# GpSimd beside DVE in the first pixel split, and a k-contiguous buffer between two transforms

## The chip, the cores and the metric

One core of a Trainium2 chip runs the whole program. The metric is the device time of one execution in microseconds. Engines are named as the profile names them: PE (TensorE matmul) with PEld (its weight load), DVE (VectorE), ACT (ScalarE), POOL (GpSimd), SP (SyncE, which issues the DMAs here).

## What is computed

The program is a chain of a Fourier operator on images and of attention and expert blocks on tokens. The change touches the operator alone, which is this, cut to what matters (64 images of 64 x 64 pixels with three channels, width 32, four layers, 12 x 12 modes kept in each of two corners):

```python
h = layer_norm(x @ fc0_w + fc0_b, ln0_g, ln0_b)          # per pixel, 3 -> 32 channels
for i in range(LAYERS):
    x_ft = jnp.fft.rfft2(h)                              # along w, then along h
    out_ft[:, :, :M1, :M2] = einsum('bixy,ioxy->boxy', x_ft[:, :, :M1, :M2], w1)
    out_ft[:, :, -M1:, :M2] = einsum('bixy,ioxy->boxy', x_ft[:, :, -M1:, :M2], w2)
    x1 = jnp.fft.irfft2(out_ft)
    x2 = conv_w[i] applied to the channels of h, + conv_b[i]
    h = layer_norm(x1 + x2, ln_g[i], ln_b[i])            # gelu except in the last layer
h = gelu(gelu(h @ fc1_w + fc1_b) @ fc2_w + fc2_b) @ fc3_w + fc3_b
```

What follows it (a global attention, two expert blocks, a head attention, with layer norms between them) is the same before and after.

## The kernel before

Sixteen images are one octet; a Fori loop runs over four octets, and inside it another over the layers. An octet lies in SBUF as four tiles of 128 partitions (4 images x 32 channels) x 4096 pixels: Z holds the activations, ZW their transpose, in which also the pixels land and several intermediate results lie. The norm goes through 32 chunks of 512.

**The pixel split.** The pixels come as float32 rows that the host has laid out several times over. `split_pixels` (L656 to L672) makes three bf16 parts of them in stacked partitions so that the first matmul (L393) can run in bf16: for each chunk CAST on all rows (L666), subtract on rows 64 and up (L668), CAST, subtract on rows 96 and up, CAST. Each of the five waits for the one ahead of it by the semaphore pix_step; the last adds one to pix_split. DVE does all of it. For the octets after the first it is interleaved with the MLP of the octet ahead; for the first octet the loop at L727 runs ahead of everything else. A tile is begun when its pixels are in (pix_in) and the tile ahead is done, since the bf16 parts are written over the raw pixels of other tiles. PE's first matmul waits for all 32 chunks.

**GpSimd.** Its one job in the operator is L371: once in each layer, when the layer's weights have landed (weights_in), it multiplies half of them by a sign. PE's mix waits for that (weights_signed).

**The transforms.** After a norm, DVE turns Z into ZW in 32 x 32 blocks (L633). PE transforms along w (`along_w`, L405): for each side (two tiles) and group (16 channels) the result of one image is one PSUM bank with 32 rows of h and 16 channels. `keep_u` (L682) transposes it into U in 32 x 32 blocks, sixteen times a layer, four of them (i = 0 to 3) at the end of the norm and twelve in `layer_step`. U lies in columns 0 to 31 of ZW's 64-word rows, one row for each (image, k). PE transforms along h (`along_h`, L423) out of U, half the ky modes at a time, into PSUM as (k c); DVE transposes that into MB (L701), sixteen times a layer, and counts pairs of them in v_kept. PE's mix with the weights (L463) waits for v_kept 6 of 8 for its first part, 8 of 8 for its second. What comes behind it (L323, L711, L478, L329, L499, L597, L717) goes back to pixels. SR is the norm's buffer, ten slots of 512: squares in slots 0 to 4 (SQ), inverse roots in 5 to 9 (RS).

The order of each engine's work is written out by hand, with semaphores. The lines on which the steps rest:

```python
U = [lane[:, 128 * o:128 * o + 128, 0:32].rearrange("p (i k) c -> p i c k", k=32) for o in range(SIDES)]
# keep_u
frm = PS[:, BANKS[group][img], :].rearrange("p (h c) -> p c h", h=32)
dve.transpose(U[side][:, img, KEPT_CH * group:KEPT_CH * (group + 1), :], frm).then_inc(u_kept, 1)
# along_h
frm = U[side][rows, img, :, k0:k0 + 2 * HALF_KY - 1:2].rearrange("p c k -> p k c")
# layer_step, L701
frm = PS[:, BANKS[half][2 * pair + g], 0:2 * HALF_KY * CH].rearrange("p (b k c) -> p b k c", b=2, c=CH)
kept = dve.transpose(MB[:, HALF_KY * half:HALF_KY * (half + 1), b0:b0 + 2, :].rearrange("p k b x -> p b k x"), frm)
```

Of the kernel before, what the change touches and what calls it, by code (L numbers as in the profile page):

```python
# [11 lines left out]
ALU = mybir.AluOpType  # L12
# [3 lines left out]
P = 128  # L16
BATCH, SIDE, CH = 64, 64, 32
# [4 lines left out]
TILES = OCT // TILE_IMG  # L22
PAIR = 2
SIDES = TILES // PAIR
N_OCT = BATCH // OCT
NORMS = LAYERS + 1
CHUNK = 512
CHUNKS = PIX // CHUNK
# [192 lines left out]
def operator(nc, din, hid, prm, tab, fc0c, fc1g, n_oct=N_OCT):  # L221
# [4 lines left out]
    with ExitStack() as ctx:  # L226
# [7 lines left out]
        SR = sb("SR", [P, 2 * YB, CHUNK])  # L234
        SQ, RS = SR[:, 0:YB, :], SR[:, YB:2 * YB, :]
        HALF_KY = MODES // 2
# [2 lines left out]

        zw = ZW[:, :, :].rearrange("p t n -> p (t n)")  # L240
        lane = zw.rearrange("p (r l) -> p r l", l=64)
        U = [lane[:, 128 * o:128 * o + 128, 0:32].rearrange("p (i k) c -> p i c k", k=32) for o in range(SIDES)]
        MB = lane[:, 0:MODES * OCT, 32:64].rearrange("p (k b) x -> p k b x", b=OCT)
        Y = [a.rearrange("p (y b) x -> p y b x", b=OCT) for a in (lane[:, 0:96, 0:32], lane[:, 96:192, 32:64])]
        YT = [YT0[:, :, :, :], SR[:, 0:6, :].rearrange("p a n -> p (a n)").rearrange("p (y b x) -> p y b x", b=OCT, x=32)]
# [7 lines left out]
        PIXELS = [late[:, 0:PIX], late[:, 3 * PIX:4 * PIX], late[:, 2 * PIX:3 * PIX],  # L253
                  YT0[:, :, :, :].rearrange("p y b x -> p (y b x)").bitcast(BF16)[:, 0:PIX]]
        OUT = Z[:, :, :].rearrange("p t (a o n) -> p t a o n", o=2, n=CHUNK)[:, :, :, 0, :]
        PS = ctx.enter_context(nc.psum_tensor("PS", [P, 8, CHUNK], F32))
        psf = PS[:, :, :].rearrange("p a n -> p (a n)")
        (pix_in_0, pix_in_1, pix_in_2, pix_in_3, pix_step, pix_split, weights_in, weights_signed, prepared, octet_free, out_free, vecs_ready, conv_ready, y_done, sq_done, var_done, root_done,
         half_square_done, scaled, corrected, norm_done, z_done, turned, u_mm, u_kept, v_mm, v_kept, mix_mm, passed,
         mix_kept, mix_kept_other, y_turned, t_mm, t_kept, t_kept_other, tt_mm, tt_kept_even, tt_kept_odd,  # L260
         fc1_mm, fc1_act, fc2_mm, fc2_act, fc3_mm, fc3_kept, out_sent, text_sent) = (sem(n) for n in (
             "pix_in_0 pix_in_1 pix_in_2 pix_in_3 pix_step pix_split weights_in weights_signed prepared octet_free out_free vecs_ready conv_ready y_done sq_done var_done root_done "
             "half_square_done scaled corrected norm_done z_done turned u_mm u_kept v_mm v_kept mix_mm passed "
             "mix_kept mix_kept_other y_turned t_mm t_kept t_kept_other tt_mm tt_kept_even tt_kept_odd "
             "fc1_mm fc1_act fc2_mm fc2_act fc3_mm fc3_kept out_sent text_sent").split())
        pix_in = (pix_in_0, pix_in_1, pix_in_2, pix_in_3)
        NCH = TILES * CHUNKS
        SPLIT_AT = lambda i: max(0, i - 8) * NCH // (NCH - 8)
        NM = TILES * CHUNKS
        NO = NM // 2  # L270
# [95 lines left out]
        @block.gpsimd  # L366
        def _(pool):

            with pool.Fori(0, n_oct * LAYERS) as it:
                pool.wait_ge(weights_in, it * 16 + 16)  # L370
                pool.tensor_tensor(WS[:, :, 0:CH], WS[:, :, 0:CH], t("sign").unsqueeze(2).broadcast_to([P, MODES * MODES, CH]), ALU.mult).then_inc(weights_signed, 1)  # L371

        @block.tensor
        def _(pe):
# [21 lines left out]
            def layer_step(it, n):  # L396
# [12 lines left out]
                def along_h(side, half):  # L409
                    for img in range(TILE_IMG):  # L410
                        if img % 2 == 0:
                            if side == 0:
                                pe.wait_ge(u_kept, it * 16 + 8 + 4 * half + img + 2)
                            else:
                                pe.wait_ge(v_kept, it * 8 + 2 * half + img // 2 + 1)
                            pe.sem_inc(passed, 1)
                        for ri in range(2):
                            for g in range(PAIR):
                                rows = slice(SIDE * g, SIDE * g + SIDE)
                                bank, at = BANKS[half][2 * (img // 2) + g], HALF_KY * CH * (img % 2)  # L420
                                k0 = 2 * HALF_KY * half + ri
                                frm = U[side][rows, img, :, k0:k0 + 2 * HALF_KY - 1:2].rearrange("p c k -> p k c")
                                mm = pe.matmul(PS[:, bank, at:at + HALF_KY * CH], t(f"fh{ri}")[rows, :], frm, start=(ri == 0), stop=(ri == 1))  # L423
                        if img % 2 == 1:
                            mm.then_inc(v_mm, 1)
# [199 lines left out]
        def _(dve):  # L625
            def norm(n, it=None):


                def turn(k):
                    dve.wait_ge(z_done, it * HALVES + k + 1)  # L630
                    if k >= HALVES // 2:
                        dve.wait_ge(y_done, (n + 1) * NCH)
                    dve.transpose(half_of(ZWT, k), half_of(ZT, k)).then_inc(turned, 1)  # L633

                for c in range(NCH + 1):
                    if c < NCH:
                        dve.wait_ge(root_done, n * NCH + c + 1)
                        dve.scalar_tensor_tensor(out=pixels(ZT, c), in0=of_bank(PS[:, c % YB, :]), scalar=vecs[:, 0:1],  # L638
                                                 in1=of_bank(RS[:, c % YB, :]), op0=ALU.add, op1=ALU.mult).then_inc(scaled, 1)
                        dve.wait_ge(half_square_done, n * NCH + c + 1)  # L640
                        dve.scalar_tensor_tensor(out=SQ[:, c % YB, :], in0=PS[:, YB + c % VB, :], scalar=LN_EPS,  # L641
                                                 in1=SQ[:, c % YB, :], op0=ALU.add, op1=ALU.mult).then_inc(corrected, 1)
                    if c >= 1:
                        v = c - 1
                        dve.wait_ge(corrected, n * NCH + v + 1)
                        z = pixels(ZT, v)
                        dve.scalar_tensor_tensor(out=z, in0=of_bank(SQ[:, v % YB, :]), scalar=1.5, in1=z, op0=ALU.subtract, op1=ALU.mult).then_inc(norm_done, 1)  # L647
                    if c == NCH and it is not None:
                        for i in range(4):
                            keep_u(it, i)  # L650
                    for k in range(HALVES):
                        if TURN_AT[k] == c and it is not None:
                            turn(k)
# [35 lines left out]
            def layer_step(it, n, layer, last):  # L689
# [4 lines left out]
                for side in range(SIDES):  # L694
                    for half in range(2):
                        for pair in range(TILE_IMG // 2):
                            dve.wait_ge(v_mm, it * 8 + 4 * side + 2 * half + pair + 1)
                            for g in range(PAIR):
                                frm = PS[:, BANKS[half][2 * pair + g], 0:2 * HALF_KY * CH].rearrange("p (b k c) -> p b k c", b=2, c=CH)
                                b0 = TILE_IMG * (PAIR * side + g) + 2 * pair  # L700
                                kept = dve.transpose(MB[:, HALF_KY * half:HALF_KY * (half + 1), b0:b0 + 2, :].rearrange("p k b x -> p b k x"), frm)  # L701
                            kept.then_inc(v_kept, 1)
# [22 lines left out]
            dve.memset(epsb[:, 0:1], LN_EPS)  # L725
            dve.memset(epsb[:, 1:2], 0.0).then_inc(prepared, 1)
            for i in range(NCH):  # L727
                split_pixels(0, i)
            with dve.Fori(0, n_oct) as octet:
                take_vecs(octet * NORMS, None)  # L730
                dve.wait_ge(out_free, octet + 1)
# [1086 lines left out]
```

## Time and profile before

| | us |
|---|---|
| median of 3 runs | 5884.48 (5876.71 to 5885.25) |
| the profiled execution, its own time | 5900.01 |
| its span | 5898.2 |
| start until the first pixel matmul | 124.5 |
| a layer of the first octet, from mix to mix (232.00 to 396.84) | 164.8 |

A timeline row reads: start, duration of the row in us, engine, line, operation, output <- input, count, and in brackets how long the engine had been idle and what ended that. Rows with x2 or more are merged: their duration runs from the first one's start to the last one's end. In the start DVE is busy 96.5 of 124.5 us, and PE waits; in a layer PE is busy nearly throughout except where it waits for transposes, and in the norm, where DVE, ACT and PE pass chunks on. The operator ends with the last L722 at 3588 us, the token blocks take the rest.

### The profile page before, as it was taken

To read this page: it belongs to the slowest core of one execution; us is meant where nothing else is said; L and a number is where in the kernel's file an instruction comes from. 1 tells how busy PE (TensorE), PEld (TensorE's weight loads), DVE (VectorE), ACT (ScalarE), POOL (GpSimd) and SP (SyncE) were. 2 spreads that over 40 slices of the span, in tenths; PEclk is the share of its full clock that TensorE was granted. 3 is DMA by queue.
4 is the path that set the end of the run, shared out by engine and by line. 5 is a ranking of instruction groups with operands and counts; after the bars stand their busy time and mean duration, and the time that the engine had idled before them with its cause. 6 is when DMAs were issued, how large, how long until landed. Compare 5 with 4: busy or idle time off the path is not lost. (4 is left out here: it accounts for less than half of the span.)

```text
span 5898.2 us, 120639 instructions
## 1 busy us (share of the span) xinstructions
PE 4890.0 (83%) x48958; PEld 2897.4 (49%) x48958; DVE 3429.5 (58%) x4681; ACT 3497.3 (59%) x5936; POOL 137.0 (2%) x21
## 2 busy tenths in 40 slices
PE   1888898888897898897898894999999993687686
PEld 0577762677752677752777741333333332265322
DVE  7877759777759777769777765000000005567555
ACT  1656667555677555578555574666666662354343
POOL 0000000000000000000000000000000000000000
PEclk9899899898998998998999997999999996899899
DMA  2000010000010000010000011000000000030000
GB/s 104 33 33 33 1 58 35 33 33 33 1 58 35 33 34 33 1 58 35 33 33 33 1 59 38 1 1 1 2 1 1 1 1 1 3 33 4 1 1 16
DMA packets 46366, 140.96 MB, mean 24 GB/s; under 512 B 38032, under 2 KB 40272, under 8 KB 41040
## 3 DMA queue, kind: packets, MB, share of 16 engines
q1 hardware_dynamic: 45840, 133.08, 6.3%
q8 instruction: 436, 7.14, 0.5%
q14 instruction: 90, 0.74, 0.0%
HBM read 127.36 MB, written 6.98 MB: 23 GB/s over the span
## 5 line engine op out<-in xcount | busy, mean ns | idle before, releaser
L1082 ACT ACTIVATE E<-att_ps 128x512 f32<-128x512 f32 x1278 | 750.3, 593 | 383.7 <-PE att_ps L1033 383.5
L513 PE MATMUL PS<-Z,conv_now 128*128 128x128 f32 x4096 | 805.2, 278 | 13.4 <-DVE Z L638 13.4
L387 PE MATMUL PS<-SR,tab 128*128 128x512 f32 x1280 | 701.6, 635 | 125.9 <-ACT SR L575 96.9
L514 PE MATMUL PS<-tab,ZW 96*128 96x128 f32 x4096 | 803.7, 278 | 0.0
L513 PEld LDWEIGHTS PS<-Z,conv_now 128*128 128x128 f32 x4096 | 666.6, 194 | 253.1 <-issue 217.7
L1033 PE MATMUL att_ps<-queries,XP 64*64 64x512 f32 x5112 | 732.5, 600 | 34.6 <-issue 32.2
L1045 PE MATMUL att_ps<-E,XB 64*64 64x512 f32 x5112 | 728.4, 608 | 18.6 <-ACT E L1082 12.0
L638 DVE SCALAR_TENSOR_TENSOR Z<-PS,vecs_now,SR 128x512 f32<-128x512 f32 x640 | 478.4, 747 | 411.7 <-ACT SR L579 411.7
L514 PEld LDWEIGHTS PS<-tab,ZW 96*128 96x128 f32 x4096 | 632.6, 194 | 0.0
L575 ACT ACTIVATE SR<-PS,vecs_now 128x512 f32<-128x512 f32 x640 | 435.6, 682 | 214.9 <-PE PS L514 191.7
L1097 DVE COPY sums_feature<-att_ps 128x512 f32<-128x512 f32 x18 | 12.4, 691 | 940.0 <-PE att_ps L1045 940.0
L579 ACT ACTIVATE SR<-PS,epsb 128x512 f32<-128x512 f32 x640 | 437.3, 683 | 78.5 <-PE PS L387 78.1
L581 ACT ACTIVATE SR<-SR,epsb 128x512 f32<-128x512 f32 x640 | 462.1, 722 | 20.8
L647 DVE SCALAR_TENSOR_TENSOR Z<-SR,Z 128x512 f32<-128x512 f32 x640 | 454.3, 712 | 0.0
L641 DVE SCALAR_TENSOR_TENSOR SR<-PS,SR 128x512 f32<-128x512 f32 x640 | 440.6, 688 | 1.4
L1033 PEld LDWEIGHTS att_ps<-queries,XP 64*64 64x64 f32 x5112 | 252.4, 135 | 346.2 <-issue 330.0
L1045 PEld LDWEIGHTS att_ps<-E,XB 64*64 64x64 f32 x5112 | 175.8, 133 | 444.9 <-issue 439.8
L405 PE MATMUL PS<-ZW,tab 32*32 32x512 f32 x4096 | 216.1, 880 | 199.9 <-DVE ZW L633 135.6
L323 ACT COPY ZW<-PS 128x384 f32<-128x384 f32 x64 | 51.5, 929 | 514.3 <-PE PS L463 514.3
L387 PEld LDWEIGHTS PS<-SR,tab 128*128 128x128 f32 x1280 | 209.3, 200 | 199.2 <-ACT SR L575 171.3
L633 DVE STREAM_TRANSPOSE ZW<-Z 128x2048 f32<-128x2048 f32 x128 | 283.6, 2271 | 28.2 <-ACT Z L567 28.2
L608 ACT ACTIVATE SR<-PS,prm 128x1024 f32<-128x1024 f32 x256 | 271.2, 1111 | 20.4 <-PE PS L529 20.4
(251 smaller groups left out, 6923.2 us busy)
## 6 DMA issues: line engine op xcount, KB each, us to landing
WS<-in_spec SPq DMA_DIRECT2D x16, 4608.0 KB, 14.6
ZW<-in_pix SPq DMA_DIRECT2D x20, 2048.0 KB, 15.3
tpr<-in_tokprm SPq DMA_DIRECT2D x1, 2939.0 KB, 9.5
att<-XP SPq DMA_DIRECT2D x9, 256.0 KB, 3.9
mha_v<-att SPq DMA_DIRECT2D x8, 288.0 KB, 8.6
result<-H SPq DMA_DIRECT2D x1, 2240.0 KB, 12.0
hid<-in_txt SPq DMA_DIRECT2D x4, 308.0 KB, 3.9
hid<-Z SPq DMA_DIRECT2D x64, 16.0 KB
```

The lines of the kernel that those rows point to most:

```text
L387: pe.matmul(PS[:, YB + v % VB, :], t("mean"), SQ[:, v % YB, :], start=True, stop=True).then_inc(var_done, 1)
L513: pe.matmul(block, conv[:, :], pixels(ZT, c)[:, HBLK * k:HBLK * k + HBLK, :], start=True, stop=False)
L514: mm = pe.matmul(block, TT[0:HBLK * KRI, g, 4 * j + k, :], table, start=False, stop=True)
L575: act.activation(SQ[:, c % YB, :], PS[:, c % YB, :], ACT.Square, bias=vecs[:, 0:1]).then_inc(sq_done, 1)
L579: act.activation(RS[:, v % YB, :], PS[:, YB + v % VB, :], ACT.Abs_reciprocal_sqrt, bias=epsb[:, 0:1]).then_inc(root_done, 1)
L581: act.activation(SQ[:, v % YB, :], RS[:, v % YB, :], ACT.Square, bias=epsb[:, 1:2], scale=0.5 ** 0.5).then_inc(half_square_done, 1)
L638: dve.scalar_tensor_tensor(out=pixels(ZT, c), in0=of_bank(PS[:, c % YB, :]), scalar=vecs[:, 0:1], in1=of_bank(RS[:, c % YB, :]), op0=ALU.a ...
L641: dve.scalar_tensor_tensor(out=SQ[:, c % YB, :], in0=PS[:, YB + c % VB, :], scalar=LN_EPS, in1=SQ[:, c % YB, :], op0=ALU.add, op1=ALU.mult ...
L647: dve.scalar_tensor_tensor(out=z, in0=of_bank(SQ[:, v % YB, :]), scalar=1.5, in1=z, op0=ALU.subtract, op1=ALU.mult).then_inc(norm_done, 1)
L1033: mm = pe.matmul(ps[H2 * side:H2 * side + H2, j % 4, :], XF[r:r + H2, at:at + H2], Q[r:r + H2, half, :], start=True, stop=True)
L1045: mm = pe.matmul(ps[to:to + H2, 4 + 2 * half + r, :], X[rows, j, :], E[rows, j % 4, :], start=(p == 0), stop=(j >= NJ - 2))
L1082: act.activation(E[:, j % 4, :], ps[:, j % 4, :], ACT.Exp, accum_out=SUM[:, j, bass.ds(n, 1)]).then_inc(weighed, 1)
```

## The change

Three things, in one diff.

1. In the first octet, of every eight chunks of a tile DVE splits the first five and GpSimd the last three, with the same five operations and semaphores of its own (pool_step, pool_split). DVE then waits for each of GpSimd's chunks and adds to pix_step and pix_split in its place. GpSimd begins a tile's part when the tile's pixels are in and the tile ahead is done. The sign multiplications come behind its share of the split.
2. U of side 0 lies in SR's first eight slots, (image, channel, k) with k contiguous; U of side 1 in columns 0 to 31 of the first 128 rows of ZW, one row for each (image, channel), k contiguous. along_h reads it with c outside and k inside, every second word of k, so its result in PSUM is (c k), and L701 reads that with a step of six words.
3. Since U's first side takes the place of SQ and RS, DVE waits for its own last L647 (norm_done) ahead of the four keep_u at the norm's end.

```diff
-        U = [lane[:, 128 * o:128 * o + 128, 0:32].rearrange("p (i k) c -> p i c k", k=32) for o in range(SIDES)]
+        U = [SR[:, 0:8, :].rearrange("p a n -> p (a n)").rearrange("p (i c k) -> p i c k", c=CH, k=32),
+             lane[:, 0:128, 0:32].rearrange("p (i c) k -> p i c k", c=CH)]
...
+        DVE_SPLITS = 5
...
         @block.gpsimd
         def _(pool):
 
+            count = 0
+            for i in range(NCH):
+                g, j = TILES - 1 - i // CHUNKS, i % CHUNKS
+                if j < DVE_SPLITS:
+                    continue
+                if j == DVE_SPLITS:
+                    pool.wait_ge(pix_in[g], 16)
+                    if i >= CHUNKS:
+                        pool.wait_ge(pix_split, CHUNKS * (i // CHUNKS))
+                raw, to = ZWT[g][:, CHUNK * j:CHUNK * (j + 1)], PIXELS[g][:, CHUNK * j:CHUNK * (j + 1)]
+                for k in range(5):
+                    r = slice((0, 64, 64, 96, 96)[k], P)
+                    if k % 2 == 0:
+                        part = pool.tensor_copy(to[r, :], raw[r, :])
+                    else:
+                        part = pool.tensor_tensor(raw[r, :], raw[r, :], to[r, :], ALU.subtract)
+                    if k < 4:
+                        count += 1
+                        part.then_inc(pool_step, 1)
+                        pool.wait_ge(pool_step, count)
+                    else:
+                        part.then_inc(pool_split, 1)
+                        pool.wait_ge(pool_split, count // 4)
+
             with pool.Fori(0, n_oct * LAYERS) as it:
...
-                                frm = U[side][rows, img, :, k0:k0 + 2 * HALF_KY - 1:2].rearrange("p c k -> p k c")
+                                frm = U[side][rows, img, :, k0:k0 + 2 * HALF_KY - 1:2]
...
                     if c == NCH and it is not None:
+                        dve.wait_ge(norm_done, (n + 1) * NCH)
                         for i in range(4):
                             keep_u(it, i)
...
-                                frm = PS[:, BANKS[half][2 * pair + g], 0:2 * HALF_KY * CH].rearrange("p (b k c) -> p b k c", b=2, c=CH)
+                                frm = PS[:, BANKS[half][2 * pair + g], 0:2 * HALF_KY * CH].rearrange("p (b c k) -> p b k c", b=2, c=CH)
...
             for i in range(NCH):
-                split_pixels(0, i)
+                if i % CHUNKS < DVE_SPLITS:
+                    split_pixels(0, i)
+                else:
+                    dve.wait_ge(pool_split, (i // CHUNKS) * (CHUNKS - DVE_SPLITS) + i % CHUNKS - DVE_SPLITS + 1)
+                    dve.sem_inc(pix_step, 4)
+                    dve.sem_inc(pix_split, 1)
```

What stands on GpSimd between the program's start and the sign multiplication, before:

```order
L366 UNCONDITIONAL_BRANCH [waits barrier_Pool_Activation_PE_DVE_SP_gather]
L369 UNCONDITIONAL_BRANCH
L369 ISA
L371 ISA
L371 TENSOR_TENSOR WS<-WS,tab 128x144x32 [waits weights_in]
```

The same place after, the last chunk of its twelve and the multiplication (YT and ZW are the two buffers in which pixels and parts lie, WS the weights):

```order
L384 CAST ZW<-ZW 128x512 [waits pool_split]
L386 TENSOR_TENSOR ZW<-ZW 64x512 [waits pool_step]
L384 CAST ZW<-ZW 64x512 [waits pool_step]
L386 TENSOR_TENSOR ZW<-ZW 32x512 [waits pool_step]
L384 CAST ZW<-ZW 32x512 [waits pool_step]
L395 UNCONDITIONAL_BRANCH [waits pool_split]
L395 ISA
L397 TENSOR_TENSOR WS<-WS,tab 128x144x32 [waits weights_in]
```

Sixty instructions (twelve chunks of five) now stand ahead of the multiplication. On DVE, at the end of the first tile and the beginning of the second, before, where the eighth chunk's last CAST is followed by the next tile:

```order
L666 CAST YT<-ZW 128x512
L668 TENSOR_TENSOR ZW<-ZW,YT 64x512 [waits pix_step]
L666 CAST YT<-ZW 64x512 [waits pix_step]
L668 TENSOR_TENSOR ZW<-ZW,YT 32x512 [waits pix_step]
L666 CAST YT<-ZW 32x512 [waits pix_step]
L666 CAST ZW<-ZW 128x512 [waits pix_split,pix_in_2]
```

and after, where it is the fifth chunk's:

```order
L693 CAST YT<-ZW 128x512
L695 TENSOR_TENSOR ZW<-ZW,YT 64x512 [waits pix_step]
L693 CAST YT<-ZW 64x512 [waits pix_step]
L695 TENSOR_TENSOR ZW<-ZW,YT 32x512 [waits pix_step]
L693 CAST YT<-ZW 32x512 [waits pix_step]
L693 CAST ZW<-ZW 128x512 [waits pool_split,pix_split,pix_in_2]
```

The next tile's first CAST gains the wait for GpSimd's three chunks (pool_split). On DVE at the end of a norm, before:

```order
L647 SCALAR_TENSOR_TENSOR Z<-SR,Z 128x16x32 [waits corrected] x2
L685 ISA
L687 STREAM_TRANSPOSE ZW<-PS 128x16x32 [waits u_mm]
L687 STREAM_TRANSPOSE ZW<-PS 128x16x32 x3
L630 REGISTER_ALU
```

and after (L673 is L647 of before, L714 is L687):

```order
L673 SCALAR_TENSOR_TENSOR Z<-SR,Z 128x16x32 [waits corrected] x2
L675 ISA
L712 ISA [waits norm_done]
L714 STREAM_TRANSPOSE SR<-PS 128x512 [waits u_mm]
L714 STREAM_TRANSPOSE SR<-PS 128x512 x3
```

The four transposes stand where they stood; they write SR in one run of 512 words, and a wait for norm_done stands ahead of them.

## Rows read from the trace of the kernel before

**Rows 1.** The page: busy time, share of the span, instructions of each engine.

```profile
PE 4890.0 (83%) x48958; PEld 2897.4 (49%) x48958; DVE 3429.5 (58%) x4681; ACT 3497.3 (59%) x5936; POOL 137.0 (2%) x21
```

**Rows 2.** Timeline of the start, DVE's pixel split: start us, duration us, engine, line.

```profile
26.06 0.43 DVE L666 CAST YT<-ZW 128x512 bf16<-128x512 f32 x1 [12.73 <-DMA ZW<-in_pix]
26.52 0.69 DVE L668 TENSOR_TENSOR ZW<-ZW,YT 64x512 f32<-64x512 f32 x1
...
28.43 0.88 DVE L666 CAST YT<-ZW 32x512 bf16<-32x512 f32 x2
...
51.49 8.43 DVE L666 CAST ZW<-ZW 32x512 bf16<-32x512 f32 x2
51.68 7.96 POOL L371 TENSOR_TENSOR WS<-WS,tab 128x4608 f32<-128x4608 f32 x1 [51.23 <-DMA WS<-in_spec]
...
124.06 0.42 DVE L666 CAST ZW<-ZW 32x512 bf16<-32x512 f32 x1
...
124.53 0.13 PEld L393 LDWEIGHTS PS<-ZW,fc_parts 128*128 128x128 bf16 x2 [115.87 <-DVE ZW L666]
...
133.22 0.68 DVE L647 SCALAR_TENSOR_TENSOR Z<-SR,Z 128x512 f32<-128x512 f32 x1
```

**Rows 3.** Timeline, DVE and POOL: mid-layer at 255, the second octet's first norm at 1001.

```profile
255.72 7.87 POOL L371 TENSOR_TENSOR WS<-WS,tab 128x4608 f32<-128x4608 f32 x1 [196.08 <-DMA WS<-in_spec]
...
1001.52 0.68 DVE L647 SCALAR_TENSOR_TENSOR Z<-SR,Z 128x512 f32<-128x512 f32 x1
1001.63 8.30 POOL L371 TENSOR_TENSOR WS<-WS,tab 128x4608 f32<-128x4608 f32 x1 [408.37 <-DMA WS<-in_spec]
...
1002.13 0.74 DVE L638 SCALAR_TENSOR_TENSOR Z<-PS,vecs_now,SR 128x512 f32<-128x512 f32 x1
...
1003.43 7.05 DVE L647 SCALAR_TENSOR_TENSOR Z<-SR,Z 128x512 f32<-128x512 f32 x1
```

**Rows 4.** Groups by line on POOL: line, operation, shapes, count | busy us, mean ns.

```profile
L371 POOL TENSOR_TENSOR WS<-WS,tab 128x4608 f32<-128x4608 f32 x16 | 126.9, 7929 | 3071.3 <-DMA WS<-in_spec 3071.3
L1562 POOL TENSOR_TENSOR H<-H,tpr 128x4608 f32<-128x4608 f32 x1 | 10.0, 9955 | 1957.8 <-POOLq L968 1957.8
```

**Rows 5.** Timeline of the first layer's transforms, from the norm's end to the mix.

```profile
200.66 3.64 DVE L687 STREAM_TRANSPOSE ZW<-PS 128x512 f32<-128x512 f32 x4
...
216.84 4.08 PE L405 MATMUL PS<-ZW,tab 32*32 32x512 f32 x64 [1.67 <-DVE ZW L687]
...
220.85 11.22 PE L423 MATMUL PS<-ZW,tab 64*128 64x192 f32 x128
...
224.67 4.70 DVE L701 STREAM_TRANSPOSE ZW<-PS 128x384 f32<-128x384 f32 x10
...
232.00 8.78 PE L463 MATMUL PS<-ZW,WS 128*64 128x32 f32 x288
```

**Rows 6.** Durations of one instruction by line: count, ns min/median/max; L717 by group (mean).

```profile
L687 DVE STREAM_TRANSPOSE ZW<-PS x256: 982/1002/1096, 200.7 to 3323.0; 128x512 f32<-128x512 f32 x128
L701 DVE STREAM_TRANSPOSE ZW<-PS x256: 520/540/596, 224.7 to 3331.9; 128x384 f32<-128x384 f32 x128
L323 DVE COPY ZW<-PS x32: 784/1002/1028, 236.6 to 3341.0; 128x384 f32<-128x384 f32 x32
L329 DVE COPY ZW<-PS x64: 1070/1100/1119, 245.9 to 3351.1; 128x768 f32<-128x768 f32 x64
...
L717 DVE COPY ZW<-PS 96x512 f32<-96x512 f32 x128 | 87.6, 684 | 117.0 <-PE PS L499 117.0
```

**Rows 7.** Timelines of two other layers: first L701 and the mix.

```profile
389.85 5.63 DVE L701 STREAM_TRANSPOSE ZW<-PS 128x384 f32<-128x384 f32 x12
...
396.84 3.38 PE L463 MATMUL PS<-ZW,WS 128*64 128x32 f32 x103
...
1091.29 4.79 DVE L701 STREAM_TRANSPOSE ZW<-PS 128x384 f32<-128x384 f32 x10
...
1098.82 9.68 PE L463 MATMUL PS<-ZW,WS 128*64 128x32 f32 x288
```

## What is predicted

> **What bounds the kernel now.** I read the page's busy times first: PE 83%, DVE 58%, ACT 59%, POOL 2% of the span [rows 1]. Averages don't say which engine ends a stage, so I went to the timelines of the two places that the change touches.
>
> *The start.* PE's first pixel matmul waits 115.9 us for DVE's split, and DVE works through it without a gap: each 512-pixel chunk is three CASTs of 0.42 us and two TENSOR_TENSORs of 0.69, five chained instructions in 2.82 us (from one chunk's first CAST at 26.06 to the next one's, 0.45 behind the start of the pair at 28.43) [rows 2]. The 32 chunks run from 26.06 to 124.48, 98.4 us. One thing in it is not split work: at 51.68 GpSimd starts the sign multiplication of the first weights, 7.96 us, and the CAST that DVE issues then ends 0.28 us after it, 7.5 us late [rows 2]. Without that stall the split is 90.9 us, all of it on the path.
>
> *A layer, sixteen times.* Behind the norm DVE and PE hand each other four tiles at a time. L687 (keep_u) turns a 128x512 PSUM bank into U; PE's second along_w waits 1.67 us for four of these; along_h (L423) then runs 11.2 us unbroken, and DVE follows with sixteen L701 transposes. The mix (L463) needs twelve of them. It starts at 232.00, when along_h ends, and the twelfth L701 is through at 224.67 + 12 x 0.47 = 230.3 (ten in 4.70 us) [rows 5]. So PE sets the start of the mix, and DVE has 1.7 us to spare.
>
> **The change, part by part.** The sum is made against the profiled execution, 5900.0 us; that one was 15.5 above the median of 5884.5, and I carry differences over to the median.
>
> *1. Split on two engines.* DVE keeps five chunks of each tile, GpSimd gets three. Beside one another that would be 5 x 2.82 = 14.1 us a tile in place of 22.6. But four rows of a later octet show what the two do to each other [rows 3]. While POOL's TENSOR_TENSOR runs, DVE's L638 (one operand in PSUM) takes its 0.74 as ever; L647, both operands in SBUF, takes 7.05 in place of 0.68 and ends 0.55 behind POOL's end. POOL, issued 0.11 into an L647, took 8.30 in place of the 7.93 of its group [rows 4], so it began about 0.4 later, near that L647's end. The CAST at 51.49 was stopped likewise. Every DVE instruction of the split is either such a CAST or a TENSOR_TENSOR with both operands in SBUF. I therefore let the two engines take turns.
>
> A turn behind a POOL instruction leaves DVE 0.55 us for a TENSOR_TENSOR and 0.28 for a CAST; POOL gets back in about 0.14 early (L647 ended at 1002.20, POOL's delay of 0.43 against the undelayed 7.87 of most of its rows puts its start at 1002.06). So a turn adds 0.41 or 0.14, and a chunk's five turns 2 x 0.41 + 3 x 0.14 = 1.24. POOL's own prices: its two-input op took 7.93 us, and in another stage 9.96, for 4608 elements [rows 4], so 512 cost 0.88 to 1.11; I take 1.15, the full-width second operand of the dearer row plus a little for the issue. No row has a CAST on POOL; half of the cheap row, 0.44, and the whole of the dear one, 1.11, are its ends, and with one input in place of two I take 0.6, nearer the low one. A chunk is 3 x 0.6 + 2 x 1.15 = 4.1 (3.1 to 5.6). A tile: fifteen turns, 3 x 1.24 + 3 x 4.1 = 16.0, then ten DVE instructions alone, 5.64, together 21.6. Four tiles: 86.6 against 90.9, between 75 and 105. The weights' multiplication now stands behind POOL's split. If POOL is done first it stops DVE's last chunks for the same 7.5 us; if POOL is last it hides, since the first L647 comes 8.7 us behind the last CAST [rows 2]. With turns, POOL's fifteen end before DVE's twenty-five, so I keep the stall. **Term 1: -4 us, between -24 and +15.**
>
> On this a rule of the Trainium skill ("SBUF — State Buffer", "Who interferes with whom") can be set beside rows 3: DVE and GpSimd share a pair of ports, held by one of them for a whole instruction, and what contends is a DVE op in a two-port mode or with two SBUF inputs. By that rule POOL's CASTs exclude DVE as its TENSOR_TENSOR does, which no row here shows; if they did not, the sum would lose up to 4 x 9 x 0.6 = 22 us.
>
> *2. U contiguous in k.* The count of instructions and their order stay. keep_u now writes runs of 512 (side 0) or 32 (side 1) where it wrote single words 256 bytes apart, and still reads its bank in steps of 64 bytes. along_h's output comes out as (c k), so L701, which read runs of 32, now reads single words 24 bytes apart. What does a strided PSUM read cost? DVE's L323 reads 64-byte steps and writes runs of twelve: at its quickest 0.784 us for 384 elements, where L701 with runs takes 0.540 for the same 384. L687 takes 1.002 for 512, where the plain copy L717 takes 0.684. Both surcharges are 0.62 to 0.64 ns an element [rows 6]. The copy has no strided write and yet pays the full surcharge, so I put L687's on its read, which stays, and give L701 the surcharge it did not have: 0.47 + 0.245 = 0.715 us a transpose. Twelve: 8.65 us from L701's start. From 224.67 that is 233.3 against the mix at 232.00, +1.3; from 389.85, 398.5 against 396.84, +1.7; from 1091.29, 1099.9 against 1098.82, +1.1 [rows 5, 7]. Mean 1.4; sixteen layers, **term 2: +23 us.** What lies behind the mix starts that much later, and nothing there has slack: mix, copies and T are one chain. Ends: 0 if steps of 24 bytes read freely; with the slower L323 rows (1.028, 0.49 more) 12 x 0.96 = 11.5 from L701's start, +4.3 a layer, +68.
>
> *3. The rest.* keep_u's four tiles at the norm's end wait for DVE's own last L647, since U's first side now lies in SR; behind DVE stand the turns (L633) and PE's next along_w. In the first layer L687 started at 200.66 with no gap behind L647, so this can cost 0.1 us there; elsewhere DVE waits for PE at that place. Zero. along_h's operand changes from runs of 32 words to words 8 bytes apart. PE takes 11.22 us for 128 of these, 0.46 ns a column; the mix, whose columns lie 64 and 256 bytes apart, passes 288 in 8.78 us, 0.95 ns a column [rows 5]. From nothing to 12 us a layer, then; I take zero, as the step grows to two words only.
>
> Sum: -4 + 23 = +19, that is 5919 for the profiled execution and 5903.5, +0.32%, for the median.
>
> **Rivals.**
> - *The write was L687's limit.* Then contiguous runs bring it to L717's pace, 0.32 us less each. Eight lie ahead of along_h, on the path (PE's 1.67 us wait goes), four more ahead of L701: the mix is due at 232.0 - 2.5 = 229.5 from along_h and 233.4 - 3.8 = 229.6 from L701. -2.4 a layer, -38, and with term 1 5842. For it: L329, which writes pairs 96 bytes apart from a plain read, takes 1.100 us for 768, where the slope from L701 to L717 (0.144 for 128 more) would give 0.97: writes cost something too [rows 6]. Against it: L323. It decides from 0.1 us a transpose on, where twelve of them make up the 1.4. A rule of the Trainium skill stands by it ("Advanced Engine Details and Errata", "Memory Cachelines"): SBUF wants at least two hits in a 16-byte line, which keep_u's writes did not give and now do. The same section wants PSUM read in adjacent pairs, which is the forecast's side.
> - *Steps of 24 bytes read freely, and L687 stays:* term 1 alone, 5880.
> - *GpSimd does work beside DVE*, so that the first part does what it says: 56.4 us in place of 90.9, the stall hidden, -42; with term 2 5866. Rows 3 speak against it.
> - *PE reads U slower:* a tenth of that range is 1.2 us a layer, +19 on top, 5922 and up.
>
> **How the numbers follow.** Chances: forecast 0.55, write-limited 0.22, free read 0.12, side by side 0.05, PE 0.06. About 0.2% (12 us) is what a measurement here can tell from no change. The forecast's spread, -24 to +15 on one term, 0 to +68 on the other, puts 0.40 of it slower, 0.13 within, 0.02 faster; the free read 0.08 within and 0.04 faster; side by side 0.03 faster, 0.02 within; write-limited is faster, PE slower. Together slower 0.46, within 0.23, faster 0.31. The range reaches from just below the write-limited case, 5838, to 5930: forecast and PE up to +45. Its own range for the forecast is 5880 to 5930.
>
> **What would show it.** Start: DVE and POOL instructions of the split stretched to their own time plus the other's, the first pixel matmul between 100 and 140 us, the 8 us multiplication still in DVE's way. Layer: L687's successor at 0.95 to 1.0 us, L701's at 0.75 to 0.8 in place of 0.54, the mix waiting for DVE by 1 to 2 us, where it started with along_h's end. The forecast is wrong if the first of these falls below 0.9, if the second stays under 0.6, or if along_h takes more than 11.5 us.

## The result, and the profile after

The changed kernel takes 5848.95 us (median of six runs, 5843.3 to 5851.7), the kernel before 5883.89 beside it (5876.71 to 5887.97): a ratio of 0.9941, 95% interval 0.9928 to 0.9953. That is 34.9 us faster, where +19 was forecast. The page's busy times of after answer to [rows 1]:

```profile
PE 4879.0 (83%) x48958; PEld 2895.3 (49%) x48958; DVE 3365.2 (58%) x4621; ACT 3499.9 (60%) x5936; POOL 197.0 (3%) x81
```

POOL took on sixty instructions and 60 us. DVE lost 64 us in all, less than the 256 x 0.33 = 84 that its keep_u alone lost (below), so the split did not make DVE's time shorter. The timeline of the start shows why (it answers to [rows 2]; L693 and L695 are L666 and L668 of before, L384 and L386 their like on GpSimd, L397 is the sign multiplication):

```profile
26.27 0.98 DVE L695 TENSOR_TENSOR ZW<-ZW,YT 64x512 f32<-64x512 f32 x1
26.79 1.47 POOL L386 TENSOR_TENSOR ZW<-ZW,YT 64x512 f32<-64x512 f32 x1
27.28 1.26 DVE L693 CAST YT<-ZW 64x512 bf16<-64x512 f32 x1
28.33 0.69 POOL L384 CAST YT<-ZW 64x512 bf16<-64x512 f32 x1
...
31.66 0.98 DVE L695 TENSOR_TENSOR ZW<-ZW,YT 64x512 f32<-64x512 f32 x1
...
107.69 8.85 DVE L693 CAST ZW<-ZW 32x512 bf16<-32x512 f32 x2
108.39 7.87 POOL L397 TENSOR_TENSOR WS<-WS,tab 128x4608 f32<-128x4608 f32 x1 [0.26 <-POOL ZW L384]
...
121.89 1.46 PE L419 MATMUL PS<-ZW,fc_parts 128*128 128x512 bf16 x3 [112.84 <-DVEq L760]
```

The two engines take turns. One chunk of DVE and one of GpSimd together last from the first subtract at 26.27 to the next chunk's at 31.66, 5.39 us, where DVE alone needs 2.82 for one [rows 2]. The multiplication of 7.87 us starts as soon as GpSimd is done with its share, and the pair of CASTs that it meets lasts 8.85 us in place of 0.88. PE starts at 121.89, 2.6 us earlier than at 124.53.

The gain lies in the layers. The first layer's transforms, which answer to [rows 5] (L714 is keep_u, L431 along_w, L449 along_h, L728 the transpose that was L701, L489 the mix, L504 what PE does behind it):

```profile
198.47 2.51 DVE L714 STREAM_TRANSPOSE SR<-PS 128x512 f32<-128x512 f32 x4
...
212.49 2.81 PE L431 MATMUL PS<-ZW,tab 32*32 32x512 f32 x64 [0.57 <-DVE SR L714]
215.23 6.02 PE L449 MATMUL PS<-SR,tab 64*128 64x192 f32 x64
...
221.09 5.64 PE L449 MATMUL PS<-ZW,tab 64*128 64x192 f32 x64
...
225.41 1.05 DVE L728 STREAM_TRANSPOSE ZW<-PS 128x384 f32<-128x384 f32 x2 [0.32 <-PE PS L449]
...
226.66 8.82 PE L489 MATMUL PS<-ZW,WS 128*64 128x32 f32 x288
235.40 5.62 PE L504 MATMUL PS<-tab,YT 128*128 128x128 f32 x48
240.87 4.41 PE L504 MATMUL PS<-tab,SR 128*128 128x128 f32 x38
...
388.98 8.82 PE L489 MATMUL PS<-ZW,WS 128*64 128x32 f32 x288
```

Four keep_u last 2.51 us, where they took 3.64. PE's wait for the next four fell from 1.67 us to 0.57, and DVE now waits for PE in side 1's half of its L728, 0.32 us a pair. From the first keep_u to the mix it is 226.66 - 198.47 = 28.2 us; before, 232.00 - 200.66 = 31.3. From this mix to the next layer's it is 162.3, where it was 164.8.

The waits are not all of it. Over the whole run PE's along_w looks like this, before (L405) and after (L431): matmuls, busy us and mean ns, and PE's idle time ahead of them with what ended most of it.

```profile
L405 PE MATMUL PS<-ZW,tab 32*32 32x512 f32 x4096 | 216.1, 880 | 199.9 <-DVE ZW L633 135.6
L431 PE MATMUL PS<-ZW,tab 32*32 32x512 f32 x4096 | 206.2, 843 | 166.4 <-DVE ZW L659 119.7
```

PE's idle time fell by 33.5 us, 2.1 a layer: behind the four keep_u at the norm's end, which now let DVE's turn (L633, L659 of after) begin sooner, and behind the next four. And the same 4096 matmuls became 9.9 us shorter, 0.6 a layer. That goes with PE's granted clock. In the first layer of before it was 0.50, the lower of its two levels (1.2 GHz), during the third piece of along_w (216.84 to 220.85, behind waits of 6.78, 2.37 and 1.67 us) and for 1.15 us of along_h, and 1.00 (2.4 GHz) from 222.00 on. In after, behind waits of 5.93, 2.36 and 0.57, it was 0.51 from 212.49 to 213.50 and 1.00 from there, in the middle of that piece, which so took 2.74 us to along_h's start in place of 4.01. How early the clock rises differs from layer to layer. The durations, which answer to [rows 6] (count: ns min/median/max):

```profile
L714 DVE STREAM_TRANSPOSE SR<-PS x128: 671/675/722, 198.5 to 3266.9; 128x512 f32<-128x512 f32 x128
L728 DVE STREAM_TRANSPOSE ZW<-PS x256: 540/541/589, 217.9 to 3283.8; 128x384 f32<-128x384 f32 x128
L384 POOL CAST ZW<-ZW x27: 611/692/959, 47.9 to 107.2; 128x512 bf16<-128x512 f32 x9, 64x512 bf16<-64x512 f32 x9, 32x512 bf16<-32x512 f32 x9
L386 POOL TENSOR_TENSOR ZW<-ZW x18: 1209/1217/1485, 48.8 to 105.9; 64x512 f32<-64x512 f32 x9, 32x512 f32<-32x512 f32 x9
L449 PE MATMUL PS<-SR,tab x1024: 335/337/495, 215.2 to 3277.4; 64*128 64x192 f32 x171
```

keep_u fell from 1.002 us to 0.675. The other transpose, which now reads single words 24 bytes apart, stayed at 0.541.

### The profile page after: what moved, and what is told of

It reads as the page before. It is cut to its first block and busy times, and to the rows that moved or that the text cites. A ratio compares the mean times of both kernels' runs of the same rounds, so it can differ in the third digit from the quotient of the medians.

```text
span 5849.9 us, 120652 instructions
## 1 busy us (share of the span) xinstructions
PE 4879.0 (83%) x48958; PEld 2895.3 (49%) x48958; DVE 3365.2 (58%) x4621; ACT 3499.9 (60%) x5936; POOL 197.0 (3%) x81
## 5 line engine op out<-in xcount | busy, mean ns | idle before, releaser
L673 DVE SCALAR_TENSOR_TENSOR Z<-SR,Z 128x512 f32<-128x512 f32 x640 | 454.9, 713 | 0.0
L431 PE MATMUL PS<-ZW,tab 32*32 32x512 f32 x4096 | 206.2, 843 | 166.4 <-DVE ZW L659 119.7
L659 DVE STREAM_TRANSPOSE ZW<-Z 128x2048 f32<-128x2048 f32 x128 | 283.8, 2275 | 28.2 <-ACT Z L593 28.2
L1461 ACT ACTIVATE ffn_hidden<-ffn_ps,tpr 128x1024 f32<-128x1024 f32 x144 | 160.5, 1114 | 205.8 <-PE ffn_ps L1492 204.8
```

## The experiments

Two theories stood against each other. The prediction's: reading PSUM in steps costs 0.64 ns an element, so the layout can't have gained and the split must have. Its rival's: keep_u paid for its writes, so the layout gained and the split did little.

**Which part brings the gain.** First the split alone, with U, along_h and L701 as before:

```diff
-        U = [SR[:, 0:8, :]..., lane[:, 0:128, 0:32]...]
+        U = [lane[:, 128 * o:128 * o + 128, 0:32].rearrange("p (i k) c -> p i c k", k=32) for o in range(SIDES)]
...
-                        dve.wait_ge(norm_done, (n + 1) * NCH)
```

> The kernel before plus GpSimd's share of the first split; U, along_h and L701 as before. Theory (the layout carries the gain): the traces put the first pixel matmul at 121.9 against 124.5 us, so -2.6 us, about 5881, ratio 0.9996, no difference that can be told. Rival (the split carries it): -35 us, 5849.

Measured: 5891.65 beside 5889.14 of before, a ratio of 1.0001 (0.9992 to 1.001). Its first pixel matmul stands at 122.86. Then the layout alone, with DVE splitting all eight chunks:

```diff
-        DVE_SPLITS = 5
+        DVE_SPLITS = 8
```

> The changed kernel with all eight chunks of a tile split by DVE. Theory: -35 + 2.6 = -32 us, about 5852, ratio 0.9945; keep_u's transposes at 0.675 us, L701's at 0.54. Rival (the split carries it): within 5 us of before.

Measured: 5852.07 beside the same 5889.14, ratio 0.9935 (0.9922 to 0.9949). The layout carries the whole gain; the split moves nothing that these runs can tell.

**What eats the split's gain.** In the third kernel GpSimd holds the first sign multiplication back until all 32 chunks are split:

```diff
+            pool.wait_ge(pix_split, NCH)
             with pool.Fori(0, n_oct * LAYERS) as it:
```

> The changed kernel, where GpSimd also waits for the whole split (pix_split 32) before the first sign multiplication. Theory: the 7.9 us multiplication leaves DVE's split and lies before the first L673, which comes 8.7 us behind the split's end: first pixel matmul near 114 us, -7.7 us, about 5841. Rival: it only moves the stall into the first norm, 5849.

Measured: 5843.51, ratio 0.9917 (0.9903 to 0.993). The timeline of its start:

```profile
113.73 1.46 PE L420 MATMUL PS<-ZW,fc_parts 128*128 128x512 bf16 x3 [105.01 <-DVEq L761]
114.00 7.87 POOL L398 TENSOR_TENSOR WS<-WS,tab 128x4608 f32<-128x4608 f32 x1 [6.36 <-DVEq L761]
```

The multiplication now lies behind the split, beside PE's first matmuls, and the first of these starts 8.2 us earlier than in after. It ends at 121.87, ahead of DVE's first L674 (L673 of after) at 122.64, so it doesn't stall the norm either. All five runs (5838.86 to 5844.5) lie below all five of the layout alone (5848.07 to 5855.76). The same wait, and no split on GpSimd:

```diff
-        DVE_SPLITS = 5
+        DVE_SPLITS = 8
...
+            pool.wait_ge(pix_split, NCH)
```

> The same late sign multiplication with all chunks split by DVE. Theory: twelve chunks cost 2.82 us each on DVE against 2.56 in turns with GpSimd (5.38 for a pair less DVE's 2.82), so 3 us above sign_later, about 5844, first pixel matmul near 117 us. Rival (GpSimd's share only gets in DVE's way): level with sign_later or faster.

Measured: 5841.57, ratio 0.9914 (0.9901 to 0.9928). Its first matmul starts 2.9 us later than with the split,

```profile
116.64 1.46 PE L420 MATMUL PS<-ZW,fc_parts 128*128 128x512 bf16 x3 [107.85 <-DVE ZW L694]
```

and yet the run is level with the split's. 2.9 us is less than these runs can tell, so whether the split is worth them stays open. But one line on GpSimd's queue does what sixty instructions did not, and this kernel, without the split, is the simplest that beats both.

**What a strided write and a strided read cost.** Each image of U's first side is written in another grain, single words 128 bytes apart, pairs, fours, and the run as it is; along_h reads each in its place:

```diff
+        U1 = us[:, 0:1024].rearrange("p (k c) -> p c k", c=CH)
+        U2 = us[:, 1024:2048].rearrange("p (k c a) -> p c k a", c=CH, a=2)
+        U4 = us[:, 2048:3072].rearrange("p (k c a) -> p c k a", c=CH, a=4)
...
+                if side == 0 and img == 0:
+                    dve.transpose(U1[:, cs, :], frm).then_inc(u_kept, 1)
+                elif side == 0 and img == 1:
+                    dve.transpose(U2[:, cs, :, :], frm.rearrange("p c (k a) -> p c k a", a=2)).then_inc(u_kept, 1)
+                elif side == 0 and img == 2:
+                    dve.transpose(U4[:, cs, :, :], frm.rearrange("p c (k a) -> p c k a", a=4)).then_inc(u_kept, 1)
```

> The changed kernel, but U of side 0 has another layout for each image: single words 128 bytes apart (image 0), pairs 256 bytes apart (image 1), four words 512 bytes apart (image 2), one run of 512 (image 3); along_h reads them accordingly, the result is the same. Theory (the write sets the pace): 1.00, about 0.8, 0.675 and 0.675 us a transpose, all with the same strided PSUM read. Rival (the old buffer in ZW was slow, not the step): 0.675 for all four.

The groups by line (out <- in, count | busy us, mean ns | idle): L727 writes single words, L729 pairs, L731 fours, L733 the run; L460 is along_h.

```profile
L460 PE MATMUL PS<-SR,tab 64*128 64x192 f32 x1024 | 134.3, 423 | 0.0
...
L460 PE MATMUL PS<-ZW,tab 64*128 64x192 f32 x1024 | 90.3, 329 | 0.0
...
L727 DVE STREAM_TRANSPOSE SR<-PS 128x512 f32<-128x512 f32 x32 | 33.6, 1050 | 7.3 <-PE PS L435 6.2
...
L733 DVE STREAM_TRANSPOSE SR<-PS 128x512 f32<-128x512 f32 x32 | 21.8, 681 | 0.0
L731 DVE STREAM_TRANSPOSE SR<-PS 128x512 f32<-128x512 f32 x32 | 21.6, 675 | 0.0
L729 DVE STREAM_TRANSPOSE SR<-PS 128x512 f32<-128x512 f32 x32 | 21.5, 670 | 0.0
```

All four read PSUM alike; only the single words cost, 0.37 us, and two words side by side already cost nothing, where I had put them at about 0.8. The write was the limit. The time, one run of each, was 5903.3 beside 5895.51 of before, a loss that I had not expected: PE reads the rearranged side in 423 ns a matmul and the other in 329, and along_h is busy 134.3 + 90.3 = 224.6 us in place of after's 186.6.

The same question on a plain copy, away from the transpose: L717's tiles are copied in four permuted orders, so what comes after gets permuted values.

```diff
+                    if u % 8 == 0:
+                        copied = dve.tensor_copy(to.rearrange("p (a n) -> p a n", a=16), frm.rearrange("p (n a) -> p a n", a=16))
+                    elif u % 8 == 2:
+                        copied = dve.tensor_copy(to.rearrange("p (n a) -> p a n", a=16), frm.rearrange("p (a n) -> p a n", a=16))
+                    elif u % 8 == 4:
+                        copied = dve.tensor_copy(to.rearrange("p (n a) -> p a n", a=4), frm.rearrange("p (a n) -> p a n", a=4))
+                    else:
+                        copied = dve.tensor_copy(to.rearrange("p (n a t) -> p a n t", a=8, t=2), frm.rearrange("p (a n t) -> p a n t", a=8, t=2))
```

> The changed kernel with L717's 96x512 copy (0.684 us, PSUM to SBUF, both in order) in four orders, whose results are wrong by that permutation: read in steps of 64 bytes with the write in order; write of single words 64 bytes apart, read in order; write of single words 16 bytes apart; write of pairs 64 bytes apart. Theory (writes cost, reads don't): 0.684, 1.00, 1.00, about 0.85. Rival (a strided PSUM read costs a copy, though not a transpose): 1.00 for the first.

The groups: L747 reads in steps of 64 bytes and writes a run, L749 writes single words 64 bytes apart, L751 single words 16 bytes apart, L753 pairs 64 bytes apart.

```profile
L751 DVE COPY ZW<-PS 96x512 f32<-96x512 f32 x32 | 34.6, 1081 | 23.0 <-PE PS L525 23.0
...
L749 DVE COPY ZW<-PS 96x512 f32<-96x512 f32 x32 | 32.9, 1029 | 32.3 <-PE PS L525 32.3
...
L753 DVE COPY ZW<-PS 96x512 f32<-96x512 f32 x32 | 22.0, 688 | 21.3 <-PE PS L525 21.3
L747 DVE COPY ZW<-PS 96x512 f32<-96x512 f32 x32 | 21.7, 677 | 16.9 <-PE PS L525 16.9
```

The strided read costs nothing (0.677 us against 0.684 of the plain copy in [rows 6]); single words cost 0.35 to 0.40 us for 512, and pairs nothing, where I had put 0.85. The Trainium skill ("Advanced Engine Details and Errata", "Memory Cachelines") asks for at least two hits in each 16-byte line of SBUF; the rows agree, 0.688 with two words in a line and 1.029 or 1.081 with one. The same section wants every two consecutive elements adjacent in PSUM for best throughput, next to a line on matmuls; for these reads by DVE the measurement differs, 0.677 with steps of 64 bytes, and it decides.

**Does PE mind?** The old writing of U with the new reading, and the new writing with the old reading:

```diff
-        U = [SR[:, 0:8, :]..., lane[:, 0:128, 0:32]...]
+        U = [lane[:, 128 * o:128 * o + 128, 0:32].rearrange("p (i k) c -> p i c k", k=32) for o in range(SIDES)]
```

```diff
-                                frm = U[side][rows, img, :, k0:k0 + 2 * HALF_KY - 1:2]
+                                frm = U[side][rows, img, :, k0:k0 + 2 * HALF_KY - 1:2].rearrange("p c k -> p k c")
```

> The changed kernel with U in the addresses of before (single words 256 bytes apart), along_h and L701 in the new order. Theory: keep_u's transposes back at 1.00 us, L701's at 0.54 with its 24-byte read; PE's second along_w waits 1.7 us again; time near before's less 2.6. Rival (the gain is in what along_h and L701 read): transposes as before but the time near 5849.

> The changed kernel with U in the new addresses, but along_h in the old order (c inside, now 128 or 256 bytes apart), so that L701 reads runs of 32. Theory: 0.675 and 0.54 us for the two transposes, along_h at 11.3 to 11.7 us a layer, time near 5849. Rival (PE pays for single words): along_h above 12.5 us a layer, 16 us or more on the total.

Measured, one run of each: 6061.84 and 6011.94, beside 5895.51 of before. The groups of the first (L448 is along_h, L712 keep_u, L726 the other transpose):

```profile
L448 PE MATMUL PS<-ZW,tab 64*128 64x192 f32 x2048 | 341.3, 504 | 0.0
...
L712 DVE STREAM_TRANSPOSE ZW<-PS 128x512 f32<-128x512 f32 x256 | 231.3, 1017 | 15.8 <-PE PS L430 15.7
...
L726 DVE STREAM_TRANSPOSE ZW<-PS 128x384 f32<-128x384 f32 x256 | 133.2, 558 | 164.7 <-PE PS L448 164.7
```

and of the second (along_h and keep_u):

```profile
L449 PE MATMUL PS<-SR,tab 64*128 64x192 f32 x1024 | 171.8, 503 | 0.0
L449 PE MATMUL PS<-ZW,tab 64*128 64x192 f32 x1024 | 170.0, 500 | 0.0
...
L714 DVE STREAM_TRANSPOSE SR<-PS 128x512 f32<-128x512 f32 x128 | 80.2, 684 | 6.5 <-PE PS L431 5.6
```

The transposes do what the write theory says: 1.017 and 0.684 us for keep_u, 0.558 for the transpose with the 24-byte read. Both times are far from what I expected. The second's rival had named PE as the one that pays, but with 16 us or more: where its columns are single words 512 bytes apart (first kernel) or 128 and 256 (second), a matmul takes 500 to 504 ns in place of 323 (the median of before) to 337. The first kernel's along_h is busy 341.3 us where before has 16 x 11.2 = 179 [rows 5]: 162 of the 166 us by which it is slower. The second's is busy 171.8 + 170.0 = 341.8 us, after's 186.6: 155 us, and it is 116 slower than before where after is 35 faster, 151 together. So U's layout has two customers, DVE's write and PE's read: the change pays because k contiguous gives DVE runs and leaves PE every second word, 8 bytes apart, which it reads at nearly the old pace.

**Which of the sixteen transposes count.** The new layout for side 0 alone, and for side 1 alone (side 0 then in SR with single words 128 bytes apart, read as before):

```diff
-              lane[:, 0:128, 0:32].rearrange("p (i c) k -> p i c k", c=CH)]
+              lane[:, 128:256, 0:32].rearrange("p (i k) c -> p i c k", k=32)]
```

```diff
-        U = [SR[:, 0:8, :].rearrange("p a n -> p (a n)").rearrange("p (i c k) -> p i c k", c=CH, k=32),
+        U = [SR[:, 0:8, :].rearrange("p a n -> p (a n)").rearrange("p (i k c) -> p i c k", c=CH, k=32),
```

> The changed kernel with the new U for side 0 alone; side 1 lies as before (single words 256 bytes apart, side 1's L701 reads runs of 32). Theory (the gain is eight transposes ahead of along_h): the four at the norm's end and the next four keep 0.675 us, side 1's eight go back to 1.0 and lie beside along_h, where DVE has 1.7 us to spare: nearly all of the gain stays, 5849 to 5855. Rival (every transpose counts alike): half of it, 5867.

> The changed kernel with side 0 written as single words 128 bytes apart into the same SR slots (along_h reads side 0 in runs of 32, as before) and side 1 new. Theory: side 0's eight transposes back at 1.0 to 1.05 us on the path, so no gain of the layout left: 5880 to 5888. Rival: half of it, 5867.

Measured: side 0 alone 5855.39, ratio 0.9944 (0.993 to 0.9957); side 1 alone 5894.23, ratio 1.0005 (0.9996 to 1.0014). The first layer with side 0 alone:

```profile
211.48 3.85 PE L431 MATMUL PS<-ZW,tab 32*32 32x512 f32 x64 [0.57 <-DVE SR L716]
215.55 3.67 DVE L716 STREAM_TRANSPOSE ZW<-PS 128x512 f32<-128x512 f32 x4 [0.73 <-PE PS L431]
...
226.41 8.81 PE L491 MATMUL PS<-ZW,WS 128*64 128x32 f32 x287
```

and with side 1 alone:

```profile
211.59 3.64 DVE L716 STREAM_TRANSPOSE SR<-PS 128x512 f32<-128x512 f32 x4
215.38 4.08 PE L431 MATMUL PS<-ZW,tab 32*32 32x512 f32 x64 [1.67 <-DVE SR L716]
```

Side 0's eight transposes stand between two pieces of PE's work, and its wait of 1.67 us goes only with them. Side 1's slow last four (3.67 us) run beside along_h and are covered: from this mix to the next, at 388.19, it is 161.8 us, where after has 162.3. What the new reading costs PE shows here too, at the full clock: side 0's half of along_h, read the new way, lasts 5.86 us, side 1's, read the old way, 5.29, where after's second half lasts 5.57.

**More of the same?** keep_mix writes single words too. Read in steps, it can write runs of twelve:

```diff
-            src = ...rearrange("p (y x b) -> p y x b", x=MODES, b=OCT)
-            return copy(Y[part][:, 2 * i:2 * i + 2, :, 0:MODES].rearrange("p y b x -> p y x b"), src)
+            src = ...rearrange("p (y x b) -> p y b x", x=MODES, b=OCT)
+            return copy(Y[part][:, 2 * i:2 * i + 2, :, 0:MODES], src)
```

> The changed kernel with the copies behind the mix (L325) in another order: PSUM read in steps of 64 bytes, SBUF written in runs of twelve words, where it was read in order and written in single words 256 bytes apart; the result is the same. Theory (single-word writes cost, strided PSUM reads don't): DVE's copy from 0.78 to 1.02 us down to 0.54, ScalarE's from 0.84 to 1.02 down to about 0.5; on the path 0.75 us a layer, -12 us, about 5837. Rival (reads and writes cost alike, as the prediction had it of this line): both stay at 0.8 to 1.0 and the time at 5849.

Its durations:

```profile
L325 ACT COPY ZW<-PS x64: 478/482/487, 232.0 to 3291.3; 128x384 f32<-128x384 f32 x64
L325 DVE COPY ZW<-PS x32: 545/558/559, 232.0 to 3290.9; 128x384 f32<-128x384 f32 x32
```

and the timeline of PE from the first mix on:

```profile
227.34 8.82 PE L489 MATMUL PS<-ZW,WS 128*64 128x32 f32 x288
236.09 5.62 PE L504 MATMUL PS<-tab,YT 128*128 128x128 f32 x48
241.55 5.52 PE L504 MATMUL PS<-tab,SR 128*128 128x128 f32 x48
```

The copies fell by a third and more (the medians in after were 0.918 on ScalarE and 0.899 on DVE), the time did not: 5850.09, ratio 0.9937 (0.9924 to 0.9951). My expectation missed. PE goes from the mix straight into the first half of L504, 5.62 us long, and into the second half without a wait; so it did in after (235.40 and 240.87). The copies lay under PE's work already.

Last, all of it together, with keep_t writing runs of twelve as well, the sign held back and no split:

```diff
-            src = psf[:, at:at + 768].rearrange("p (y h r) -> p y h r", h=SIDE, r=2)
-            return copy(T[:, g, :, 6 * half:6 * half + 6, :].rearrange("p h y r -> p y h r"), src)
+            src = psf[:, at:at + 768].rearrange("p (y h r) -> p h y r", h=SIDE, r=2)
+            return copy(T[:, g, :, 6 * half:6 * half + 6, :], src)
```

> U as in the changed kernel, all chunks split by DVE, the first sign multiplication behind the split, L325 writing runs of twelve words and L331 runs of twelve in place of pairs. Theory: layout_sign_later's 0.9914 less 12 us for L325 and up to 3 for L331: about 5827, ratio 0.989. Rival (L325's order is neutral): 0.9914.

```profile
L331 ACT COPY ZW<-PS x64: 799/800/802, 233.0 to 3299.7; 128x768 f32<-128x768 f32 x64
L331 DVE COPY ZW<-PS x64: 919/958/959, 235.7 to 3301.1; 128x768 f32<-128x768 f32 x64
```

Measured: 5841.84, ratio 0.9917 (0.9904 to 0.9931), so 0.989 was missed: no better than with the two lines alone, though L331 fell (in after ScalarE's took 1.116 us, DVE's 1.104).

## Why the prediction was wrong

- **What bounds the kernel: right, but for the clock.** In a layer the mix started with along_h's end, behind waits for DVE; after, it still does, and what came off those waits (2.1 us a layer) came off the time. That a shorter wait also brings the higher clock sooner stands nowhere in the prediction.
- **Term 1, the split: right in mechanism and nearly in size.** -4 us forecast, -2.6 in the trace, 1.0001 in the runs. A chunk of each engine in turns: 1.24 + 4.1 = 5.34 against 5.39. That close it is by luck: GpSimd's CAST took 0.69 for 0.6, its subtract 1.21 (1.48 in the first tile) for 1.15, so its five take 4.5 for 4.1, and the turns cost 0.9 for 1.24. The stall stayed; the run with the sign held back took it away. By the Trainium skill's rule ("SBUF — State Buffer", "Who interferes with whom") a CAST on GpSimd shuts DVE out as its subtract does. The trace agrees: DVE's subtract at 28.58 could take 0.68 and took 0.99; it ends at 29.57, 0.55 behind the end of GpSimd's CAST (28.33 + 0.69), as L647 of [rows 3] ended 0.55 behind GpSimd's end:

```profile
28.58 0.99 DVE L695 TENSOR_TENSOR ZW<-ZW,YT 32x512 f32<-32x512 f32 x1
```

- **Term 2, "I put L687's on its read, which stays": this step failed.** It rested on L323, said to read steps of 64 bytes and write runs of twelve. The code says otherwise:

```python
src = PS[:, MIX_BANKS[part][i], 0:2 * MODES * OCT].rearrange("p (y x b) -> p y x b", x=MODES, b=OCT)
return copy(Y[part][:, 2 * i:2 * i + 2, :, 0:MODES].rearrange("p y b x -> p y x b"), src)
```

  Both sides run over b last: the bank is read in order, and Y, whose b rows are 64 words long, is written in single words 256 bytes apart. The row's surcharge of 0.64 ns an element was real, and single-word writes have a part in both rows: the copy with runs took 0.558, keep_u 0.675 with its read unchanged, and L701 stayed at 0.541 with the step that was to cost it 0.245. (That L323's median, 1.002, is so much dearer than its quickest stays open.) Read rightly, the row that spoke against the rival "the write was L687's limit" speaks for it. In place of +23 us the layers gave -(34.9 - 2.6) = -32.3 by the medians, or 2.0 a layer; the layout alone gave 37.1, or 2.3; in the two traces, of which before's lies 15.5 above its median, the fifteen steps from the first mix to the last shrank from 3099.3 to 3056.5 us, 2.85 each. In the sum itself twelve times 0.715 is 8.58, not 8.65, which is worth 1 us in all.
- **Term 3: nearly right.** The wait for norm_done was put at 0.1 us at most in the first layer. keep_u moved 2.2 us earlier there and the first matmul 2.6, so 0.4 lies in between: from the start of the norm's last two L647 to keep_u it was 200.66 - 199.46 = 1.20 us and became 198.47 - 197.06 = 1.41 (L673), so 0.2 of it lies where the new wait stands; the rest has no name here. along_h, put at zero from a range to 12 us, went from 232.00 - 220.85 = 11.15 to 226.66 - 215.23 = 11.43, +0.3 a layer. Part of before's 11.15 ran at the lower clock; with 5.29 for a half at the full clock, the old reading would take an estimated 10.6, so the new one itself costs about 0.8. The two kernels that cross writing and reading show what lies at the far end of that range: 500 ns a matmul, some 10 us a layer.
- **The rivals.** The write-limited case gave 5842 and a gain of 2.4 a layer, against 2.0 to 2.85 measured, and no other case came as near to 5849. It had 0.22, the forecast 0.55. Its mechanism is the one that the runs show, but its number is helped by luck: it had neither the clock (0.6 a layer) nor along_h's 0.3, which go opposite ways, and some 0.4 of the traces' 2.85 lies elsewhere and stays open. Steps of 24 bytes did read freely (0.541), which only the free-read rival had said; the write-limited one still began from a surcharge on L701. GpSimd did not work beside DVE, and rows 3 had said so.
- **What would show it** named its own refutation: the first transpose below 0.9 and the second below 0.6. Both came.

## What to carry to other kernels

Before an access pattern is priced by a row elsewhere, write out which index runs innermost on each side of that row's instruction; a surcharge that two rows share says only that they have something in common. Here single words without a neighbour in SBUF cost half as much again to write, and to read as PE's columns; steps of 24 and 64 bytes in PSUM cost DVE's reads nothing, so the stride was better off there. And a faster instruction shows in the time only where another engine waits for it: eight of keep_u's sixteen did, keep_mix did not. Where it does, look at the granted clock too: with a shorter wait PE's next matmuls can run faster as well. And holding back one GpSimd instruction was worth more than handing GpSimd three eighths of the split.

## What was not expected of the hardware

- PE pays for single-word columns: 64x192 f32 matmuls of 500 to 504 ns in place of 323 to 337. In the kernel of four grains side 0, half of which PE reads in single words, took 423 on average.
- Two adjacent words suffice for DVE: 0.670 us in pairs, 0.675 in fours, 0.681 in runs, 1.050 alone. But not everywhere: L331's pairs, 96 bytes apart, still cost 1.104 us on DVE and 1.116 on ScalarE for 768 elements, and runs of twelve 0.958 and 0.800. Why these pairs cost something is left open.
- ScalarE gains from runs as DVE does: keep_mix took it 0.482 us, where it took 0.918.
- With DVE's transposes shorter, PE's matmuls became shorter too: along_w, unchanged, was busy 206.2 us in place of 216.1, and in the first layer the granted clock rose in the middle of its last piece, where before it rose only in along_h.
- A CAST to bf16 on GpSimd costs 0.69 us for 512 elements, hardly more than half of its subtract at 1.21.
